# Cross-attention and mixture-of-experts kernel: context and key weights loaded ahead of the query weights, with the projections and lists reordered

## The diff under test

The queue loads the context with the key weights first, then the query weights. `ITEMS` begins with key tile 0, and the queries take its second place, in the banks, the buffers and the counts of the semaphores. On TensorE the warming products wait for the head transfer, the query projection stands behind the first halves of key tiles 1 and 2, and the value products of tiles 0 and 2 are cut up and set between. The lists of ScalarE and VectorE are reordered to suit; one product of value tile 2 moves ahead, with a wait for the scaled queries, whose bank it overwrites.

```diff
-    ITEMS = [("q", 0), ("k", 0), ("k", 1), ("k", 2)]
+    ITEMS = [("k", 0), ("q", 0), ("k", 1), ("k", 2)]
...
             sp.dma_start(head_sb[:, :], head).then_inc(head_in, 16)
+            for k in range(KT):
+                sp.dma_start(ck[:, k, :], ck_in[:, k, :]).then_inc(ck_landed[k], 16)
             for i in range(2):
                 ks = slice(i * KT // 2, (i + 1) * KT // 2)
                 sp.dma_start(w_q[:, ks, :], w_qv[0][:, ks, :]).then_inc(wq_in[i], 16)
-            for k in range(KT):
-                sp.dma_start(ck[:, k, :], ck_in[:, k, :]).then_inc(ck_landed[k], 16)
...
                 elif i == RAW_Q:
-                    sp.wait_ge(kq_done, 1)
+                    sp.wait_ge(kq_done, ITEMS.index(("q", 0)) + 1)
...
             context_hi(0)
             key_weights_hi(0)
             squares(0)
+            context_hi(1)
             rsqrt_guess(0)
-            context_hi(1)
             key_weights_hi(1)
+            value_weights_hi(0)
             squares(1)
-            query_hi()
+            value_weights_hi(1)
             rsqrt_guess(1)
-            value_weights_hi(0)
-            value_weights_hi(1)
             squares(2)
             evacuate(0, 0)
             evacuate(0, 1)
             squares(3)
+            query_hi()
             rsqrt_guess(2)
-            copy_v(0)
             evacuate(1, 0)
             evacuate(1, 1)
+            copy_v(0)
             exps(0)
...
             context_lo(0)
             key_weights_lo(0)
             sums(0)
+            context_lo(1)
             newton_steps(0)
             normed(0)
-            context_lo(1)
+            key_parts(0)
             key_weights_lo(1)
+            value_weights_lo(0)
             sums(1)
+            sums(2)
+            newton_steps(1)
+            normed(1)
+            value_weights_lo(1)
             query_lo()
-            newton_steps(1)
-            value_weights_lo(0)
-            value_weights_lo(1)
-            normed(1)
-            key_parts(1)
-            sums(2)
             sums(3)
             newton_steps(2)
             normed(2)
...
             def project_v(t, ks=range(KT)):
                 r0, rows = MT[t]
+                if t == 2:
+
+                    pe.wait_ge(kn_made, ITEMS.index(("q", 0)) + 1)
...
+            pe.wait_ge(head_in, 16)
             keep_warm(5, at_bank[:, 1, :])
             pe.wait_ge(xn_made, 1)
-            pe.wait_ge(head_in, 16)
...
-            project_q()
             project_first_keys()
             project_k(1, range(KT // 2))
             project_k(2, range(KT // 2))
+            project_q()
             project_k(1, range(KT // 2, KT))
             pe.wait_ge(id16_made, 1)
             stack_transposes(0)
             project_k(2, range(KT // 2, KT))
-            project_v(0)
+            project_v(0, range(KT // 2))
             project_v(1, range(KT // 2))
+            project_v(2, range(1))
+            project_v(0, range(KT // 2, KT))
             stack_transposes(1)
             project_v(1, range(KT // 2, KT))
             pe.wait_ge(consts, CONSTS_V)
             scores(0)
-            project_v(2, range(1))
+            project_v(2, range(1, 2))
             stack_transposes(2)
             scores(1)
             values(0)
-            project_v(2, range(1, 2))
             scores(2)
```

## The computation

```python
def _L0_xattn_ref(x, context, Wq, Wk, Wv):        # x: 8x100x512 (layernormed), context: 8x361x512
    q = x @ Wq.T; k_raw = context @ Wk.T; v_raw = context @ Wv.T
    ...                                            # 32 heads of 16; k and v interleaved in kv
    q = _rmsnorm(q)
    k = _rmsnorm(k)
    scores = jnp.einsum('bhnd,bhmd->bhnm', q, k) * scale
    attn = jax.nn.softmax(scores, axis=-1)
    out = jnp.einsum('bhnm,bhmd->bhnd', attn, v)
...
x = x + _L0_xattn_ref(_layernorm(x, axis=-1), ctx_2048, Wq, Wk, Wv)
x = x + _L0_ffn_ref(_layernorm(x, axis=-1), gate_w, w_gate, w_up, w_down)   # 16 experts of 352, top 6, silu(g) * u
```

## Where the time went without the edit

| | |
|---|---|
| median of 3 runs | 154.74 us (154.34 to 154.84) |
| profiled execution, its own time | 155.4 us |
| its span on the slowest core | 153.3 us (cores: 151.8 to 153.3) |
| PE / DVE / ACT busy | 92% / 80% / 64% of the span |
| DMA moved | 39.23 MB, mean 256 GB/s |
| granted TensorE clock | 0.998 to 1.000 on the eight cores |

### One profiled run, no edit

How to read it: one execution, slowest core, us unless ns; L and a number is a source line. 1 busy time by engine, 2 the same in 40 slices (tenths; PEclk the granted TensorE clock), 3 DMA queues, 4 the chain that set the end, 5 groups by cost and what they waited for, 6 DMA issues and landing times.

```text
span 153.3 us, 2356 instructions; the slowest of 8 cores (151.8 to 153.3 us)
## 1 busy us (share of the span) xinstructions
PE 141.5 (92%) x917; PEld 97.1 (63%) x917; DVE 122.8 (80%) x160; ACT 98.7 (64%) x101; POOL 1.5 (1%) x16
## 2 busy tenths in 40 slices
PE   6299969989899799999999999999999999999992
PEld 1134546766567377777777777777777777777682
DVE  0401899988998888999998989898998989899341
ACT  3003669086999579994958869494958859490210
POOL 2000000000000000000000000000000000000000
PEclk9999999999999999999999999999999999999999
DMA  4999999999400899999999999999999999600001
GB/s 123 209 247 297 315 344 340 306 329 338 199 0 4 250 274 284 323 331 342 338 331 340 363 334 334 327 349 344 340 342 349 342 321 323 254 0 0 0 0 53
DMA packets 6277, 39.23 MB, mean 256 GB/s; under 512 B 692, under 2 KB 892, under 8 KB 2044
## 3 DMA queue, kind: packets, MB, share of 16 engines
q1 hardware_dynamic: 6268, 39.10, 78.3%
HBM read 38.90 MB, written 0.20 MB: 255 GB/s over the span
## 4 chain that ended last, share of the span: by engine, by line
PE 67%; DVE 13%; DMA 7%; issue 5%; ACT 4%; SPq 1%; ACTq 0%
PE g_bank L946 20%; PE u_bank L946 20%; PE y_bank L967 18%; DMA ck<-in_ck 7%; PE at_bank L957 2%; DVE ms L549 2%; PE acc_bank L856 2%; DVE wv_lo L635 1%; PE s_bank L837 1%; ACT probs L424 1%; DVE kn L574 1%; ACT k_t L410 1%; PE lg_bank L996 1%; PE g_bank L996 1%; DVE k_stack L592 1%
## 5 line engine op out<-in xcount | busy, mean ns | idle before, releaser
L540 DVE TENSOR_TENSOR w_lo<-raw,w_hi 128x2048 fp32r<-128x2048 f32 x33 | 74.5, 2282 | 0.1
L382 ACT ACTIVATE w_hi<-raw 128x2048 fp32r<-128x2048 f32 x31 | 57.3, 1913 | 0.0
L510 ACT ACTIVATE a_hi<-at_bank 128x400 fp32r<-128x400 f32 x11 | 5.6, 506 | 25.1 <-PE at_bank L957 25.1
L967 PE MATMUL y_bank<-w_hi,a_hi 128*100 128x512 f32 x40 | 15.8, 395 | 0.0
L967 PE MATMUL y_bank<-w_hi,a_lo 128*100 128x512 f32 x40 | 15.7, 394 | 0.0
L967 PE MATMUL y_bank<-w_lo,a_hi 128*100 128x512 f32 x40 | 15.7, 392 | 0.0
L946 PE MATMUL u_bank<-w_hi,h_hi 128*100 128x512 f32 x44 | 14.4, 408 | 0.0
L946 PE MATMUL g_bank<-w_hi,h_hi 128*100 128x512 f32 x44 | 13.9, 396 | 0.3 <-ACT h_hi L493 0.3
L946 PE MATMUL g_bank<-w_lo,h_hi 128*100 128x512 f32 x44 | 13.7, 394 | 0.0
L946 PE MATMUL g_bank<-w_hi,h_lo 128*100 128x512 f32 x44 | 13.7, 393 | 0.0
L946 PE MATMUL u_bank<-w_lo,h_hi 128*100 128x512 f32 x44 | 13.7, 393 | 0.0
(11 more groups left out here) (143 smaller groups left out, 194.9 us busy)
## 6 DMA issues: line engine op xcount, KB each, us to landing
raw<-in_w_moe SPq DMA_DIRECT2D x33, 1024.0 KB, 16.1
ck<-in_ck SPq DMA_DIRECT2D x4, 448.0 KB, 11.4
w_q<-in_w_qv SPq DMA_DIRECT2D x2, 512.0 KB, 7.1
w_v<-in_w_qv SPq DMA_DIRECT2D x2, 512.0 KB, 14.7
head_sb<-in_head SPq DMA_DIRECT2D x1, 352.0 KB, 4.1
out<-x SPq DMA_DIRECT2D x2, 100.0 KB
```

Source lines behind the costliest of these rows:

```text
L382: nc.scalar.activation(part(u, 0)[:, :, :], raw[raw_index(u)][:, :, :], ACT.Copy).then_inc(hi_made, 1)
L510: nc.scalar.activation(a_parts[j % 2][0][:, :, :].rearrange("p k t -> p (k t)"), at_bank[:, j % 2, 0:FT * N], ACT.Copy).then_inc(a_hi_made, 1)
L540: nc.vector.tensor_tensor(part(u, 1)[:, :, :], raw[raw_index(u)][:, :, :], part(u, 0)[:, :, :].bitcast(F32), ALU.subtract).then_inc(lo_mad ...
L967: last = nc.tensor.matmul(y_bank[0:N, :], a_parts[j % 2][a][:, f, :], part(u, b)[:, f, :], start=(j == 0 and f == 0 and n == 0), stop=(j = ...
```

## Forecast, written ahead of the run

The front was bound by the second context slice's landing, then VectorE's list: 4.2 us earlier landing, mostly lost, puts the second key tile's stack at 33.5 us, about 1.4 us earlier, reaching the end whole: 153.4 us, range 152.1 to 154.9 us.

## On the chip

New time over old: 0.993, so faster.

The kernel with the change took 153.84 us (median), the kernel before 154.83 us in the runs beside it: ratio 0.993, 95% interval 0.9913 to 0.9947, by that ratio about 1.1 us faster. The ratio leaves out one run of each kernel in a slower state (169.15 and 169.77 us). The profiled execution took 153.84 us; its slowest core spans 152.0 us, against 153.3 us before.

The account below looks back on a forecast made before the run.

Parts of the forecast that it names:

- the forecast 33.5 us: End of VectorE's work at the front: second key tile's stack ready at 33.5 us rather than 34.95 us, about 1.4 us gained.
- a gain at the front reaches the end whole: From the exponential at 36.40 us on: ScalarE full to 47 us, then TensorE without a gap, so a gain carries through.
- The landing of the second context slice: First long wait of the chain: the slice needs 1.3 MB instead of 2.4 MB, landing near 9.5 us instead of 13.75 us.
- most of it is lost again at the first keys' squares: VectorE splits first halves by 12.6 us, then waits until about 14.2 us for all four slices and the first keys' squares.
- What the list behind it costs: VectorE's list from about 14.2 us to the second tile's stack: 18.4 us of work plus about 0.9 us of in-order waits.
- The wait for the second tile's squares: In VectorE's list, behind the query's guess: an in-order wait, part of about 0.9 us with the second context half's.
- the second context half: In VectorE's list: an in-order wait for it, part of about 0.9 us with the wait for the second tile's squares.
- VectorE's list binds up to that stack: After the second context slice lands, VectorE works almost without pause to the second key tile's stack, 34.95 us before the change.
- The slower side, queries at half pace: Query products on TensorE at 0.81 us each, 6.48 us for eight, hold VectorE's list 2.8 us longer: 156.1 us; slower 0.15.

## Afterwards

### Why the prediction was right, and where it missed

The prediction was 153.4 us, faster with a chance of 0.70; the kernel took 153.84 us, 1.1 us faster by the ratio. The direction, the place and the size hold. Two terms of its sum and one of its claims do not, and part of the closeness is luck: on the slowest core the first reduction came 0.7 us earlier than forecast and the list behind it took 0.9 us longer, so that the second key tile's stack was ready at 33.74 us, near the forecast 33.5 us.

- **Main cause.** The kernel is faster because VectorE's first reduction of squares, with which the long in-order part of the front begins, starts at 12.7 to 13.6 us on the eight cores instead of 15.3 to 16.8 us: 2.6 us earlier in the mean, of which a longer stretch of work from there to the first gate product took back 1.2 us. It takes both halves of the change. With the transfers put back and the new lists kept, that reduction started at 17.3 to 19.1 us and the kernel took 158.11 us; with the new transfers and the old lists it started at 19.8 to 21.1 us and the kernel took 160.39 us. The stretch behind the reduction took 36.7 to 37.0 us in the kernel before, 37.5 to 38.7 us with the change, and 37.5 to 38.0 and 36.7 to 37.6 us in these two, so the time followed the reduction's start.

- **That a gain at the front reaches the end whole: right.** The stack of the second key tile, the exponential behind it and the first gate product each came 1.21 us earlier on the slowest cores of the two traces.

- **The landing of the second context slice, forecast for 9.5 us, 4.2 us earlier: nearly right.** On the slowest cores it was taken up at 8.61 us instead of 13.83 us, 5.2 us earlier; over the eight cores at 8.0 to 8.7 us instead of 12.4 to 13.8 us, 4.6 us earlier in the mean. The sum of the DMA rates before, done again, reaches the 2.4 MB at 12.1 us and the 1.3 MB at 7.7 us, 4.4 us apart. In the Trainium skill, "DMA: Bandwidth & Descriptors", Queues, rings and completion order, each DMA engine consumes the descriptors of a ring in ring order, though a later one may finish its write first; 8.61 us with the context issued first, and 13.83 us behind 1 MB of query weights, agree with that order.

- **That most of it is lost again at the first keys' squares: right in kind, too large in size.** They need all four slices. VectorE had split the first halves by 11.6 us (forecast 12.6 us), idled 1.92 us for the squares, and the reduction started at 13.54 us (forecast near 14.2 us). On the slowest cores 5.2 us at the slice became 3.2 us at the reduction (16.76 less 13.54).

- **What the list behind it costs, 18.4 us of work and 0.9 us of waits, 19.3 us together: a term is missing.** It took 33.74 - 13.54 = 20.2 us on the slowest core, 2.4 us of it waits and 17.8 us the rest, so the work was put 0.6 us too high and the waits 1.5 us too low. The wait for the second tile's squares was there as forecast, 0.87 us; none came for the second context half, and 0.41 us went to a wait for a guess. The missing term is the value weights. The new list of ScalarE splits them ahead of the queries' squares, and on that core they landed at 19.9 us: ScalarE waited 4.4 us and VectorE 1.14 us. On a core where they landed in time (16.7 us) the list took 18.95 us.

- **That VectorE's list binds up to that stack: true of the core with the late value weights only.** On the core where they landed at 16.7 us, the chain leaves VectorE at 20.0 us, with the split of the second half of the key weights, and goes through TensorE's list without a gap until 31.2 us. This agrees with what splitting the value weights later did, which was nothing: side by side the two kernels took 153.75 and 153.59 us. When the key weights' second half was also split earlier, TensorE's wait of 0.9 us for it went, the stretch behind the reduction fell from 37.5 to 36.9 us on ordinary cores, and the kernel took 152.92 us (ratio 0.987, against 0.993 and 0.9916 for the change in two measurements).

- **The slower side, queries at half pace: did not come.** The eight query products took 3.59 us instead of 6.48 us, now that they follow the key products without a pause. The pace that it feared was there when the transfers alone changed: 6.20 us, behind 7.63 us without work.

What stays open is how much the late value weights cost the median time of the change; side by side it was below what these runs can tell. On another core of the same trace that ended within 0.1 us of the slowest, the value weights came at 17.06 us and the time was lost in a pause of TensorE near 44 us, whose cause no run shows.

### What to carry to other kernels

When a transfer is moved forward, follow it to the first operation that needs the last piece of it, and ask there what comes earlier: on the slowest cores 5.2 us at one slice were 3.2 us at the first reduction and 1.2 us at the first gate product. An order of transfers and the lists of the engines are one decision: each half of this change alone cost 3.3 or 5.5 us, and both together gained 1.1 us. A wait taken off VectorE was worth nothing here while TensorE's list was full over the same stretch; look at the chain of an ordinary core beside that of the slowest, since they may be held by different things.

### What the runs showed of the hardware

The same list of transfers landed at different times on the eight cores: in one execution of the changed kernel the split of the value weights' first half could start anywhere from 16.1 to 19.9 us, and on four cores, at 17.9 us or later, it started only after a wait of 2.8 to 4.4 us. The stretch of compute behind the first reduction varied by 1.2 us over the eight cores there; with the value weights split later it was within 0.03 us on all eight.

The pace of plain float32 products of 512 columns differed by a factor of two with what came before them: 0.45 us each for the queries right behind other products, 0.78 us after 7.63 us without work, 0.89 us for six of the first keys' after waits of 3.32 and 0.64 us, and 0.81 us in the kernel before, after a wait of 0.66 us. The granted clock was recorded as 0.55 over the third of these stretches and as 1.00 over the three others, so a recorded 1.00 did not mean the fast pace; the duration of a product told more.
